# Cross-attention of a decoder layer on Trainium2: another order of the work of all four engines, and identity matmuls on TensorE where it waits

### Which function is being tuned?

```python
x = x + attn(layernorm(x))                     # 16 heads of 16, relative positions
x = x + xattn(layernorm(x), ctx_1024, mask)    # 77 keys: the stage that is changed
x = x + ffn(layernorm(x))                      # product-key experts

def xattn(x, y, padding_mask):
    q = (x @ Wq.T + bq).reshape(b, s1, h, d)
    k, v = split((y @ Wkv.T + bkv).reshape(b, s2, 2, h, d))
    q = _ln(q, qn_w, qn_b) * scale             # over the 16 channels of a head
    k = _ln(k, kn_w, kn_b)
    attn = where(padding_mask, einsum('bihd,bjhd->bhij', q, k), -inf)
    return einsum('bhij,bjhd->bihd', softmax(attn), v) @ Wo.T + bo

def ffn(x):                                    # its first step lies in the changed stage
    sim = einsum('bthpd,hkpd->pbthk', (rmsnorm(x) @ wq), keys)   # 16 groups of 64
    s1, i1 = top_k(sim[0], 16); s2, i2 = top_k(sim[1], 16)
    ...
```

### What was edited?

It moves the steps of the stage on all four engines, splits two steps, and adds 40 matmuls whose results nobody reads. It adds no load from memory and removes no arithmetic.

- **VectorE.** `Keys.normalise` is split: `values` (the mean of Wq's columns first, then v and the mask) stays at the end of self-attention, the normalisation of the keys comes after `add_x(0)`. Of the x tiles three are added before the first is normalised. `query_affine(1)` to `(3)` come later, `(2)` after `softmax(0)`. The search starts after the first 8 of the 16 groups of scores; each long step is cut into pieces between which the results of the tiles stand.
- **ScalarE.** `keys.affine` comes after the first root, `copy_km` later; `exp(2)` after the root of the first result and the two table loads around it; the scores' halves are copied one by one, the first ahead of `exp(3)`, and the table load for roots after both.
- **GpSimd.** The block-diagonal keys wait for all four normalised x tiles (`z_ready`, QTILES); the four additions of the bias go behind the first queries' low parts.
- **TensorE.** `fill(bank, times)` issues matmuls of the identity's bits, read as bf16, 128 x 128 times 128 x 256, into a bank of `ps_t` that is free: 12 before `last_transposes`, 3 before `last_outs`, 5 before the keys' transposes, 5 before `x_transposes(0)`, 3 and 8 before `query_transposes(0)` and `(1)`, 4 before `transposes(0)`. The rest is another order, shown below.

The diff, cut to its core:

```diff
-    def normalise(self, dve):
-        nc, w, k_st, ps_v = self.nc, self.w, self.k_st, self.ps_v
-        kv = self.kx[0:S2].rearrange("p (h d) -> p h d", d=DH)
+    def values(self, dve):
...
+        mean, heads = self.wq_mean, w["wq_bq"].rearrange("p (n d) -> p n d", d=DH)
+        self.then(dve, nc.vector.tensor_reduce(mean[:, :], heads, AX_X, ALU.add))
+        nc.vector.tensor_scalar(mean[:, :], mean[:, :], 1.0 / DH, None, ALU.mult).then_inc(self.mean_ready, 1)
...
-        nc.vector.tensor_scalar(mean[:, :], mean[:, :], 1.0 / DH, None, ALU.mult).then_inc(self.mean_ready, 1)
+
+    def normalise(self, dve):
+        nc, k_st = self.nc, self.k_st
+        kv = self.kx[0:S2].rearrange("p (h d) -> p h d", d=DH)
...
-            for i in range(QTILES):
-                add_x(i)
-                if i >= 1:
-                    norm_x(i - 1)
-            norm_x(QTILES - 1)
+            add_x(0)
+            keys.normalise(dve)
+            add_x(1)
+            add_x(2)
+            norm_x(0)
+            norm_x(1)
+            add_x(3)
+            norm_x(2)
+            norm_x(3)
 
 
             def query(i):
...
             query_sums(1)
+            query_affine(0)
             query(3)
-            query_affine(0)
+            query_sums(2)
             query_norm(1)
-            query_sums(2)
-            query_affine(1)
             query_norm(2)
             query_sums(3)
-            query_affine(2)
+            query_affine(1)
             query_norm(3)
             softmax(0)
+            query_affine(2)
             query_affine(3)
             softmax(1)
             softmax(2)
...
+            dve.wait_ge(sim_copied, 1)
+            nc.vector.memset(carrier[:, 0:1], 0.0)
+            then(best_keys(nc, top, sim, range(FH)))
+            copy_cT(1)
+            positions_of_best(nc, top, topi, sim, range(6))
             dve.wait_ge(sim_copied, 2)
-            nc.vector.memset(carrier[:, :], 0.0)
-            then(best_keys(nc, top, sim))
-            copy_cT(1)
-            positions_of_best(nc, top, topi, sim, range(8))
+            nc.vector.memset(carrier[:, 1:2], 0.0)
+            then(best_keys(nc, top, sim, range(FH, GS)))
             result(1)
+            positions_of_best(nc, top, topi, sim, range(6, 12))
             context(2)
-            positions_of_best(nc, top, topi, sim, range(8, 12))
+            then(positions_of_best(nc, top, topi, sim, range(12, GS)))
+            copy_cT(2)
+            then(next_keys(nc, top, sim))
             norm_result(1)
-            copy_cT(2)
-            then(positions_of_best(nc, top, topi, sim, range(12, GS)))
-            then(next_keys(nc, top, sim))
+            positions_of_next(nc, top, topi, sim, range(4))
+            context(3)
             result(2)
-            context(3)
-            then(positions_of_next(nc, top, topi, sim))
             copy_cT(3)
+            positions_of_next(nc, top, topi, sim, range(4, 8))
             norm_result(2)
-            then(pair_sums(nc, top, cand))
+            positions_of_next(nc, top, topi, sim, range(8, 12))
             result(3)
-            then(best_sums(nc, cand, val))
...
             exp(0)
+            query_high(2)
+            copy_km(2)
+            copy_pT(0, range(NG))
+            copy_km(3)
+            exp(1)
...
-            exp(2)
             nc.scalar.activation(spare[:, 2:3], w["eps2"][:, 0:1], ACT.Sqrt)
             deviation(0, r_var, r_sd)
             nc.scalar.activation(spare[:, 0:1], w["eps2"][:, 0:1], ACT.Exp)
+            exp(2)
             weigh(0)
             copy_pT(2, range(2))
+            copy_scores(0)
+            copy_pT(2, range(2, 3))
             exp(3)
+            copy_scores(1)
+            copy_pT(2, range(3, NG))
+            copy_pT(3, range(2))
             nc.scalar.activation(spare[:, 3:4], w["eps2"][:, 0:1], ACT.Sqrt)
...
-            copy_pT(2, range(2, NG))
-            copy_pT(3, range(1))
             deviation(1, r_var, r_sd)
-            copy_pT(3, range(1, NG))
+            copy_pT(3, range(2, NG))
+            deviation(2, r_var, r_sd)
             weigh(1)
-            deviation(2, r_var, r_sd)
...
             keys.centred(pool)
+
+            pool.wait_ge(z_ready, QTILES)
             for part in range(2):
                 if part:
                     keys.low(pool)
...
+            query_low(0)
+            query_low(1)
+            add_bias(0)
+            query_low(2)
+            for i in range(1, QTILES):
+                add_bias(i)
+            query_low(3)
...
+            kept = ident[:, :].bitcast(BF16)
+
+            def fill(bank, times):
+
+                for _ in range(times):
+                    nc.tensor.matmul(bank[:, 0:2 * P], kept[:, 0:P], kept[:, :], start=True, stop=True)
+
+            fill(ps_t[:, 0, :], 12)
             projection.last_transposes(pe, ctx_ready)
+            fill(ps_t[:, 1, :], 3)
+            projection.last_outs(pe)
+            fill(ps_t[:, 1, :], 5)
             keys.transposes(pe, ps_t[:, 1, :])
-            projection.last_outs(pe)
...
+                if i < 2:
+                    fill(ps_t[:, i % 2, :], (3, 8)[i])
+                pe.wait_ge(qn_ready, i + 1)
...
+            pe.wait_ge(keys_in, 2 * 16)
+            pe.wait_ge(keys.v_ready, 1)
+            key_products(0)
+            fill(ps_t[:, 0, :], 5)
             x_transposes(0)
-            pe.wait_ge(keys_in, 2 * 16)
...
             query_transposes(1)
-            query_transposes(2)
             pe.wait_ge(kbd_ready, 2)
             pe.wait_ge(q_added, QTILES)
             scores(0)
+            query_transposes(2)
             query_transposes(3)
             key_products(2)
+            key_products(3)
             scores(1)
-            key_products(3)
...
+            fill(ps_t[:, 0, :], 4)
             transposes(0, range(NG))
             scores(2)
 
             pe.wait_ge(km_copied, KM_CHUNKS)
             context(0)
-            transposes(1, range(NG))
+            transposes(1, range(2))
+            scores(3)
             out_t(0)
-            scores(3)
+            transposes(1, range(2, NG))
             out(0)
             context(1)
             norm_transposes(0)
             transposes(2, range(2))
-            key_scores()
-            transposes(2, range(2, NG))
+            key_scores(0)
+            transposes(2, range(2, 3))
             out_t(1)
+            key_scores(1)
+            transposes(2, range(3, NG))
+            transposes(3, range(1))
+            out(1)
+            transposes(3, range(1, 2))
             context(2)
-            out(1)
-            transposes(3, range(NG))
-            norm_transposes(1)
+            transposes(3, range(2, NG))
             out_t(2)
             context(3)
             out(2)
             out_t(3)
+            norm_transposes(1)
+            out(3)
             norm_transposes(2)
-            out(3)
             norm_transposes(3)
...
```

71 lines of the change are left out of this document (32 added, 39 removed).

### What does the profiler show before the change?

The page is one execution under the profiler, slowest core; times in us unless marked ns, Lnnn a source line. Parts: engine busy times, 40 slices in busy tenths (PEclk is TensorE's granted clock), DMA queues, the critical chain, the costliest instruction groups (busy, mean ns, idle before and its releaser), DMA issues. The chain is left out here.

```text
span 545.7 us, 12481 instructions; the slowest of 8 cores (537.4 to 545.7 us)
## 1 busy us (share of the span) xinstructions
PE 481.0 (88%) x4554; PEld 407.8 (75%) x4554; DVE 453.5 (83%) x1585; ACT 350.6 (64%) x609; POOL 224.9 (41%) x268
## 2 busy tenths in 40 slices
PE   1989999999999999998889996596599999589877
PEld 1457788888888888887678875294597899489776
DVE  4768899999999998998769566799999999997930
ACT  2447788888888888887244730338936953962920
POOL 4058777777777777752620000010620430061030
PEclk9999999999999999999589875599699999899969
DMA  8233122222222222164890000000000000000000
GB/s 226 63 83 66 34 45 48 50 46 46 49 45 51 47 46 44 31 238 148 271 352 37 1 1 1 1 2 2 1 2 1 13 2 2 11 2 1 2 12 10
DMA packets 12681, 29.09 MB, mean 53 GB/s; under 512 B 4044, under 2 KB 6348, under 8 KB 11980
## 3 DMA queue, kind: packets, MB, share of 16 engines
q1 hardware_dynamic: 12620, 28.30, 19.4%
HBM read 18.72 MB, written 1.05 MB: 36 GB/s over the span
## 5 line engine op out<-in xcount | busy, mean ns | idle before, releaser
L314 PE MATMUL g_ps<-g_trig_r,b_uv 128*128 128x512 f32 x384 | 112.5, 401 | 1.8 <-issue 1.3
L530 DVE CUSTOM_DVE_ANT_0 b_sx<-g_ps,b_odd 128x512 f32<-128x512 f32 x128 | 83.0, 686 | 15.9 <-ACT b_odd L430 14.2
L563 DVE TENSOR_TENSOR b_pT<-g_ps,b_pT 128x512 f16<-128x512 f32 x128 | 81.6, 679 | 0.8 <-ACT b_pT L441 0.8
L441 ACT CAST b_pT<-g_ps 128x512 f16<-128x512 f32 x128 | 68.8, 589 | 19.4 <-PE g_ps L325 19.4
L1942 POOL TENSOR_TENSOR g_bench<-g_room,g_bench 128x512 f32<-128x512 f32 x28 | 35.8, 1316 | 109.1 <-ACT g_bench L1788 109.1
L314 PEld LDWEIGHTS g_ps<-g_trig_r,b_uv 128*128 128x128 f32 x384 | 67.5, 188 | 13.4 <-issue 1.4
L434 ACT ACTIVATE b_probs<-b_sx,b_nmax 128x1024 f32<-128x1024 f32 x64 | 74.2, 1160 | 2.4 <-DVE b_nmax L534 2.2
L325 PE MATMUL g_ps<-g_ident,b_probs 128*128 128x128 f32 x512 | 68.6, 277 | 0.8 <-DVE b_pT L563 0.8
L1668 PE MATMUL f_ps_h<-g_xrT,g_dn 128*128 128x128 f32 x512 | 59.8, 279 | 2.3 <-ACT g_room L1780 2.3
L1668 PEld LDWEIGHTS f_ps_h<-g_xrT,g_dn 128*128 128x128 f32 x512 | 58.7, 194 | 3.1 <-ACT g_room L1780 2.7
L1715 PE MATMUL f_ps_y<-g_up,g_bench 128*128 128x256 f32 x256 | 58.4, 388 | 1.2 <-issue 1.2
(11 more groups left out here) (225 smaller groups left out, 901.3 us busy)
## 6 DMA issues: line engine op xcount, KB each, us to landing
g_ks<-g_room SPq DMA_DIRECT2D x64, 64.0 KB, 2.4
g_dn<-in_f_dnT_dram SPq DMA_DIRECT2D x1, 4096.0 KB, 17.8
g_up<-in_f_up_dram SPq DMA_DIRECT2D x1, 4096.0 KB, 29.1
g_qv<-g_km SPq DMA_DIRECT2D x64, 32.0 KB
g_bench<-in_f_wqT_dram SPq DMA_DIRECT2D x1, 2048.0 KB, 9.4
g_room<-in_cross_dram SPq DMA_DIRECT2D x1, 2005.0 KB, 8.6
a_x<-in_x_dram SPq DMA_DIRECT2D x4, 256.0 KB, 6.2
g_qu<-g_xrT SPq DMA_DIRECT2D x32, 32.0 KB, 2.0
```

What stands on the lines that cost most here:

```text
L314: nc.tensor.matmul(ps_s[:, s % 2, w, :], uv[:, u, pu, w, q], trig_r[:, pt, w, :], start=(n == 0), stop=False)
L441: nc.scalar.copy(pT[:, s % RING, 0, 4 * g:4 * g + 4, :], ps_t[:, g, :].rearrange("p (j n) -> p j n", j=4)).then_inc(hi_done, 1)
L530: nc.vector.tensor_tensor_reduce(out=sx[:, s % 2, n * PAIRS:(n + 1) * PAIRS], in0=ps_s[:, s % 2, 0, :], in1=odd[:, s % 2, :], scale=SCALE, ...
L563: nc.vector.tensor_tensor(pT[:, s % RING, 1, keys_of, :], ps_t[:, g, :].rearrange("p (j n) -> p j n", j=4), pT[:, s % RING, 0, keys_of, :] ...
```

### What were the times without the change?

| | us |
|---|---|
| median of 3 runs | 548.03 (546.89 to 548.62) |
| the profiled execution | 547.49 |
| its span, slowest core (core 4) | 545.7 |
| spans of the eight cores | 537.4 to 545.7 |
| busy in the span: TensorE / VectorE | 481.0 (88%) / 453.5 (83%) |
| busy in the span: ScalarE / GpSimd | 350.6 (64%) / 224.9 (41%) |

### Faster or slower?

The kernel now needs 2.9% less time.

The changed kernel takes 532.3 us, the median of 4 runs (531.38 to 532.94), against 548.3 of the kernel before on the same chip. The ratio is 0.971, 95% interval 0.9685 to 0.9736: faster by 2.9%. The profiled execution took 532.73 us, its slowest core, again core 4, 530.7 of them, and the eight cores lie within 4.7 us where they lay within 8.3.

The account below looks back on a forecast made before the run. Each engine in turn is late, VectorE waiting for TensorE, mostly at 1.2 GHz on slowest core 4. Terms 4.4 + 2.1 - 1.2 + 1.2 + 2.2 + 5.3 = 14.0 us gave 534.0 us; range 526.5 to 543.

Parts of the forecast that it names:

- 1: Last transposes to first softmax: fillers keep TensorE at 2.4 GHz on every core, 4.4 us gained on core 4.
- 3: Start of the stage: products with Wout ahead of the keys, GpSimd's block-diagonal keys behind x's normalisations, 2.1 us gained.
- 4: First to third softmax: two key products ahead of `scores(1)` on TensorE make the third softmax later, 1.2 us lost.
- 5: Third to fourth softmax: order hardly changes, a faster clock alone gains 1.2 us on core 4.
- 2: Fillers at the start: they stand in waits of TensorE and cost 0 on the path, 0.13 us each.
- rival C: Up to the third softmax: TensorE becomes the bound and the change is slower, 554.4 us; chance 0.05.
- 6: Fourth softmax to first search: the search starts on half the key scores, 2.2 us gained.
- 7: First search to the experts: reordering removes waits for `out` and at the end, 5.3 us gained with the clock still low.
- 8: The experts, behind the changed stage: they take the same time, about 196 us.
- A: Start: the clock falls all the same on one of the eight cores, 540.5 us; chance 0.15.
- B: Tail: it runs at 2.4 GHz, gaining 4.0 us more there and 0.7 in term 6, 529.3 us; chance 0.13.
- D: Whole stage: the gaps only move, the start's gain is given back and the tail keeps its waits, about 548; chance 0.06.

Follow-up runs that it names:

- e2: Kernel before with the same 40 fillers at the nearest places in its old order, no other change; ratio 0.9971 to the kernel before.
- e1: Changed kernel without its 40 fillers, the new order alone; ratio 0.9782 to the kernel before.
- e11: Changed kernel with the keys' normalisation again ahead of `add_x(0)` and their transposes ahead of the products with Wout, fillers kept; ratio 0.9761 to the kernel before.
- e6: Changed kernel, but GpSimd spreads the keys block-diagonally without waiting for the four normalised x tiles; two times, 535.5 and 538.4 us, no ratio.
- e12: Changed kernel with `scores(1)` again ahead of `key_products(2)` and `(3)`; ratio 0.9759 to the kernel before.
- e7: Changed kernel with `out_t(0)`, the second half of the transposes of softmax 1 and `out(0)` ahead of `scores(3)` on TensorE; ratio 0.9735 to the kernel before.
- e10: Changed kernel, but the first search waits for both halves of the scores; ratio 0.9816 to the kernel before.
- e4: Kernel before, its old head without fillers, with the changed tail and the split of scores and search; ratio 0.9849 to the kernel before.
- e8: Changed kernel with 22 more fillers, in the contexts of tiles 2 and 3 and ahead of `out_t(2)`; ratio 0.9676 to the kernel before.

### Why was the prediction right, and where not?

The forecast was 534.0, the result 532.3, in the range. The likeliest case came: the clock held at the start, the tail stayed near 1.2 GHz, and both parts gained. The time is near the forecast partly by luck. On core 4 the stage gained 16.5 where the terms say 14.0, and the terms missed by +1.2 (1 and 3 together), +1.6, -1.1, -0.4 and +1.2; the later begin of the stage and the longer experts then took 1.5 back. Two steps failed by their reason, 4 and 5.

1. **The clock at the start, +4.4, and 2. the fillers at 0.** The size came: cores 2 and 4, which differed by 4.4, both take 17.65, and the clock is 1.00 on all eight cores from 250 to 285. The cause was put too simply. Term 1 gave the gain to the fillers alone, yet in the old order they bring core 4 from 25.4 only to 22.3 (e2), and the new order without them brings the slowest core from 25.4 to 20.2 (e1). Only both hold the clock on every core. By the row, `258.17 1.47` for twelve below, a filler takes 0.12 us, so 0.067 for 128 columns was the right base. The estimate of 0.22 by the Trainium skill (TensorE: Matmul & The Clock Gate, Part 3, The mechanism), which the prediction weighed, was not borne out.

```profile
258.17 1.47 PE L1415 MATMUL g_ps<-g_ident 128*128 128x256 bf16 x12
...
259.77 0.66 PE L886 MATMUL g_ps<-g_ident,g_ctx 128*128 128x128 f32 x4
...
260.72 1.99 PE L889 MATMUL g_ps<-g_room,g_aT 128*128 128x256 f32 x8
```

3. **The order of the start, +2.1: it was 3.3**, core 2 before against the cores of e1 that keep the clock, 21.0 and 17.7. Core 2 did not keep it quite: it is at 0.50 from 261 to 264, which is why its eight products with Wout took 3.40 us. That weighs little: on core 7 of e2, at 1.00 there, the first transposes of x begin 6.99 us behind the last transposes and on core 2 7.16. The products with Wout ahead of the keys are worth 1.1 instead of 2.2 - 0.65 (e11). GpSimd behind the normalisations is worth 1.8 instead of 1.2 (e6), and the 0.7 that was to come back at the queries' multiplications did not: the four took 0.42 to 0.48 us. Three begin behind the spread of the keys. The first begins at 271.38 on core 4 and GpSimd's second part at 271.66, beside it, and it is not held up: it took 0.48. Something else was caught instead, which the prediction did not see. The mask's instruction now falls beside `centred` on GpSimd and takes 1.46 us on core 4; in the old order it takes 0.19. Before, and after:

```profile
258.68 0.19 DVE L838 TENSOR_SCALAR g_mask_bias<-g_mask 128x77 f32<-128x77 uint8 x1
```

```profile
260.26 1.46 DVE L840 TENSOR_SCALAR g_mask_bias<-g_mask 128x77 f32<-128x77 uint8 x1
261.65 0.41 DVE L1128 TENSOR_TENSOR g_x<-g_ps,g_x 128x256 f32<-128x256 f32 x1
```

```profile
260.18 1.49 POOL L866 TENSOR_TENSOR g_room<-g_room,g_wq_mean 128x768 f32<-128x768 f32 x1 [0.46 <-DVE g_wq_mean L836]
```

It starts just behind GpSimd's and ends with it. Most of it lies in the wait for the first product; no run took it away, so what it costs is open.

4. **Two key products ahead of `scores(1)`, -1.2: the sign was wrong.** The segment gained 0.35, and the piece by itself is worth +1.5 (e12). Two errors stand in the step. It summed the durations of matmul groups as if each began where the last ended, but they overlap: `scores(0)` of 1.94 us is followed after 1.77, so the second scores came 5.7 us behind the first and not 6.5. So the third softmax, placed 13.8 us behind `scores(0)`, came at 12.3. And it did not ask what `scores(1)` would be waiting for without the products: 1.45 us, until VectorE has cleared the banks (e12). The wait of 1.06 ahead of the third softmax is gone; a second affine step between the first two softmaxes (0.45) and a wait of 0.22 take most of it back. That wait of 0.22 stands ahead of the second softmax, where about 1 was promised; so rival C had nothing to stand on.

5. **Third to fourth softmax, +1.2: 0.15.** No filler stands there, and the clock still falls behind `context(0)` on six of the eight cores. Core 4 after:

```profile
287.37 3.75 PE L1492 MATMUL g_ps<-g_v,d_pT 77*128 77x17 f32 x32
290.96 1.97 PE L1482 MATMUL g_ps<-g_ident,d_sc 128*77 128x128 f32 x8
292.58 2.67 PE L1469 MATMUL g_ps<-d_kbd,d_qT_r 128*128 128x308 f32 x12
```

The same transposes took 1.04 us at 283 and the same scores 1.94; the clock is 0.97 in 287 to 291 and 0.50 in 291 to 294. The step assumed that fewer waits make a faster clock; TensorE had no wait here and lost it. Also, its price is void as such: e7 shows that a fourth softmax 1.3 us earlier does not bring the search forward.

6. **The search on half the scores, +2.2: 1.8** on core 4 in the segment, 2.5 alone (e10).

7. **The tail, +5.3: 6.5** on core 4. It was 33.84 and is 27.34, and it is the order's, whatever the head (e4); the clock over the tail is nearly the same, 0.60 before and 0.65 after. Of the 8.0 us of waits for `out` one of 1.24 is left, with 1.9 for a context. The step expected 1.4 of wait for `context(2)`, 1.9 for `context(3)` and 0.7 around `result(2)`. The second and third came, as 1.9 and 1.2; the first did not, because `context(2)` ran in 3.64 us, at 2.4 GHz. The 5.98 us at which the step priced a slow context were of a mixed stretch, 0.58; wholly at 1.2 GHz it takes 6.84. Waits of core 4 from 300 on, and the last context:

```profile
DVE d_ri L1190 <- PE g_ps L1492: 1.9, 1, 1.9
...
DVE g_x L1202 <- PE g_ps L1509: 1.2, 1, 1.2
```

```profile
315.43 0.69 PE L1502 MATMUL g_ps<-g_ident,d_cx 128*128 128x128 f32 x2 [0.75 <-DVE d_cx L1192]
315.91 6.84 PE L1492 MATMUL g_ps<-g_v,d_pT 77*128 77x17 f32 x32
```

8. **The experts, unchanged at about 196.** They took 194.0 to 197.1, on core 4 1.0 more than before. In all profiles of this study the same code takes 193.6 to 200.4 us, and what sets it is open.

Of the other promises: the spans lie closer, and the normalisations of x take 0.48 us. The first product with Wout missed its bound of 260 by 0.4 on core 2, because the stage began 1.4 later there; it comes 0.95 behind the last transposes instead of 3.03. No multiplication of the queries took over 1 us. The search comes 6.8 to 7.2 us behind the fourth softmax where 6 to 7 were said, and the tail of 27.3 us lies below the promised 28 to 30.

Of the rivals, A is what e1 shows, a clock that falls at the start on some cores, and with the fillers it fell on none. B's clock came only with fillers in the tail (e8). C's waits for scores are 0.6 us in all. D would have left the stage as long as it was.
